# Attention edges sorted in rows of five blocks of 128 columns in place of eight

## The diff under test

A row of the attention's list has 640 columns: 80000 edges are 625 to a row and 15 pads. Merges 1 to 7 sort runs of 128, as before; merges 8 and 9 work on the first four blocks of 128, and merge 10 and each cross merge order the five blocks by a network of eight block comparisons in four levels (`FIVE`, a tuple by level of pairs of blocks and of which results go to the other buffer), followed by the seven stages within blocks. A comparison marked LOW or HIGH writes one of its results in place. The turns of a cross merge come in a group of three tiles and one of two, in place of two groups of four. The toggle by a constant moves from merge 10 to merge 1. The second edge list goes by the same steps as before.

```diff
 
 A_NODES = 5000
 A_EDGES = 80000
-A_W = 1024
+A_W = 640
+A_ROOM = 1024
+A_BLOCKS = A_W // P
...
+def row_sort_steps():
+
+    merges, cur = [], 0
+    for k in range(1, ROW_MERGE + 8):
+        steps, cross = [], k - ROW_MERGE
+        if k == 1:
+            steps.append((("toggle", 0), cur, 1 - cur))
+            cur = 1 - cur
+        if cross > 0:
+            steps.append((("enter", cross), cur, cur))
+            to = (cur + cross + 1) % 2
+            steps += [(("group", g, cross), cur, to) for g in range(GROUPS)]
+            cur = to
+        if cross >= 0:
+            to = 1 - cur if cross == 0 else cur
+            steps.append((("blocks", FIVE_AFTER_HALVES if cross == 0 else FIVE), cur, to))
+            cur = to
+        for s in reversed(range(k if cross < 0 else 7)):
+            what = ("runs", k) if k <= 7 else ("halves", k) if cross < 0 else ("ascend", None)
+            steps.append(((*what, 1 << s), cur, 1 - cur))
+            cur = 1 - cur
+        merges.append(steps)
+    return merges, cur
+
+
 GROUPS = 2
-A_MERGES, A_LAST = sort_steps(A_W)
+ROW_MERGE = 10
+
+
+BOTH, LOW, HIGH = range(3)
+FIVE = ((((0, 2), BOTH), ((1, 4), BOTH)), (((1, 3), LOW), ((2, 4), HIGH)), (((0, 1), BOTH), ((2, 3), BOTH)), (((1, 2), LOW), ((3, 4), LOW)))
+FIVE_AFTER_HALVES = ((((0, 2), BOTH), ((1, 4), BOTH)), (((1, 3), HIGH), ((2, 4), HIGH)), (((0, 1), HIGH), ((2, 3), HIGH)), (((1, 2), LOW), ((3, 4), LOW)))
+A_MERGES, A_LAST = row_sort_steps()
 G_MERGES, G_LAST = sort_steps(G_W)
-FLIP_FROM = A_W.bit_length()
+FLIP_FROM = ROW_MERGE + 1
+
+
+def flip_banks(spans):
+
+    out, bank = [], 0
+    for lo, hi in spans:
+        out.append([(bank + n, at, min(at + 512, hi)) for n, at in enumerate(range(lo, hi, 512))])
+        bank += len(out[-1])
+    return out
+
+
+A_SPANS, G_SPANS = ((0, 3 * P), (3 * P, A_W)), ((0, G_W // 2), (G_W // 2, G_W))
+A_BANKS, G_BANKS = flip_banks(A_SPANS), flip_banks(G_SPANS)
 
...
         list_nodes = rr.take(G_W, I32)
-        far_edge = list_nodes[:, A_W:].bitcast(F32)
+        far_edge = list_nodes[:, A_W:2 * A_W].bitcast(F32)
...
             sp.wait_ge(a_list_set, 1)
-            for out, src in ((d_asrc, a_key[1 - A_LAST]), (d_adst, a_key[A_LAST]), (d_adstq, list_nodes[:, 0:A_W])):
+            for out, src in ((d_asrc, a_key[1 - A_LAST][:, 0:A_W]), (d_adst, a_key[A_LAST][:, 0:A_W]), (d_adstq, list_nodes[:, 0:A_W])):
                 sp.dma_start(out.rearrange("(p j) -> p j", p=P), src.bitcast(I32)).then_inc(a_list_out, 16)
...
-            def sort_flips(merge, key):
-
-                banks = key[0].shape[1] // 512 // GROUPS
+            def sort_flips(merge, key, banks):
+
                 for what, src, dst in merge:
                     if what[0] not in ("enter", "group"):
                         continue
                     for g in range(GROUPS) if what[0] == "enter" else what[1:2]:
                         flips[0] += 1
                         pe.wait_ge(flip_in, flips[0])
-                        for blk in range(4 * banks * g, 4 * banks * (g + 1)):
-
-                            held = key[1 - (src if what[0] == "enter" else dst)]
-                            last = turn(ps[blk // 4][:, blk % 4 * P:(blk % 4 + 1) * P], held[:, blk * P:(blk + 1) * P])
-                            if blk % 4 == 3:
-                                last.then_inc(flip_done, 1)
+                        held = key[1 - (src if what[0] == "enter" else dst)]
+                        for bank, lo, hi in banks[g]:
+                            for at in range(lo, hi, P):
+                                last = turn(ps[bank][:, at - lo:at - lo + P], held[:, at:at + P])
+                            last.then_inc(flip_done, 1)
...
-            def sort_flips(merge, key):
-                per = key[0].shape[1] // 512 // GROUPS
+            def sort_flips(merge, key, spans):
                 for what, src, dst in merge:
                     if what[0] not in ("enter", "group"):
                         continue
                     for g in range(GROUPS) if what[0] == "enter" else what[1:2]:
-                        for bank in range(per * g, per * (g + 1)):
+                        for bank, lo, hi in spans[g]:
                             banks[0] += 1
                             act.wait_ge(flip_done, banks[0])
-                            nc.scalar.copy(key[dst][:, bank * 512:(bank + 1) * 512], ps[bank][:, :]).then_inc(flip_taken, 1)
+                            nc.scalar.copy(key[dst][:, lo:hi], ps[bank][:, 0:hi - lo]).then_inc(flip_taken, 1)
...
-            def sort(merge, key, filled):
-
-                cols = key[0].shape[1]
-                per = cols // GROUPS
-
-                def turned(banks):
-                    flipped[0] += banks
-                    dve.wait_ge(flip_taken, flipped[0])
-
-                def turn(banks):
-                    dve.sem_inc(flip_in, 1)
-                    flipped[1] += banks
-
+            def turned(banks):
+                flipped[0] += banks
+                dve.wait_ge(flip_taken, flipped[0])
+
+            def all_turned():
+                if flipped[0] < flipped[1]:
+                    turned(flipped[1] - flipped[0])
+
+            def turn(banks):
+                dve.sem_inc(flip_in, 1)
+                flipped[1] += banks
+
+            def enter(key, src, cross, spans, banks):
+                for g, (lo, hi) in enumerate(spans):
+                    step(ts(key[1 - src][:, lo:hi], key[src][:, lo:hi], const[:, C_TOGGLE + cross:C_TOGGLE + cross + 1], ALU.mult))
+                    turn(len(banks[g]))
+
+            def cross_merge(key, src, g, cross, spans, banks):
+                at = slice(*spans[g])
+                turned(len(banks[g]))
+                for n in range(cross):
+                    compare(key[(src + n) % 2][:, at], key[(src + n + 1) % 2][:, at], 1 << (cross - 1 - n))
+                turn(len(banks[g]))
+
+            def two_ways(s, d, k, dist, width):
+
+                n_runs = width >> k
+                room = -(-n_runs // 2) * (2 << k)
+                pat = "p (a s b h d) -> p a s b h d"
+                b_ = (1 << k) // (2 * dist)
+                sv = s[:, 0:room].rearrange(pat, s=2, b=b_, h=2, d=dist)
+                dv = d[:, 0:room].rearrange(pat, s=2, b=b_, h=2, d=dist)
+                for way in range(2):
+                    n_ = (n_runs + 1 - way) // 2
+                    lo, hi = sv[:, 0:n_, way, :, 0], sv[:, 0:n_, way, :, 1]
+                    tt(dv[:, 0:n_, way, :, 0], lo, hi, (ALU.min, ALU.max)[way])
+                    ins_ = tt(dv[:, 0:n_, way, :, 1], lo, hi, (ALU.max, ALU.min)[way])
+                step(ins_)
+
+            def sort(merge):
+
+                key = g_key
                 for what, src, dst in merge:
                     s, d = key[src], key[dst]
                     if what[0] == "toggle":
                         step(ts(d, s, const[:, C_TOGGLE + what[1]:C_TOGGLE + what[1] + 1], ALU.mult))
                     elif what[0] == "enter":
-                        for g in range(GROUPS):
-                            at = slice(g * per, (g + 1) * per)
-                            step(ts(key[1 - src][:, at], s[:, at], const[:, C_TOGGLE + what[1]:C_TOGGLE + what[1] + 1], ALU.mult))
-                            turn(per // 512)
+                        enter(key, src, what[1], G_SPANS, G_BANKS)
                     elif what[0] == "group":
-                        g, cross = what[1:]
-                        at = slice(g * per, (g + 1) * per)
-                        turned(per // 512)
-                        for n in range(cross):
-                            compare(key[(src + n) % 2][:, at], key[(src + n + 1) % 2][:, at], 1 << (cross - 1 - n))
-                        turn(per // 512)
+                        cross_merge(key, src, *what[1:], G_SPANS, G_BANKS)
                     else:
-                        if flipped[0] < flipped[1]:
-                            turned(flipped[1] - flipped[0])
+                        all_turned()
                         k, dist = what[1:]
                         if k is None:
                             compare(s, d, dist)
                         else:
-                            block = 2 << k
-                            used = -(-filled // block) * block
-                            pat = "p (a s b h d) -> p a s b h d"
-                            b_ = (1 << k) // (2 * dist)
-                            sv = s[:, 0:used].rearrange(pat, s=2, b=b_, h=2, d=dist)
-                            dv = d[:, 0:used].rearrange(pat, s=2, b=b_, h=2, d=dist)
-                            for way in range(2):
-                                lo, hi = sv[:, :, way, :, 0], sv[:, :, way, :, 1]
-                                tt(dv[:, :, way, :, 0], lo, hi, (ALU.min, ALU.max)[way])
-                                ins_ = tt(dv[:, :, way, :, 1], lo, hi, (ALU.max, ALU.min)[way])
-                            step(ins_)
```

(85 more changed lines are left out.)

## What the kernel has to compute

```python
x = x + conv(group_norm(x), mixed_circulant(weight, alphas))     # x is (32, 64, 16, 16)
t = to_tokens(x)                                                 # 8192 tokens of 64 channels
t = t + attn(layer_norm(t), k, v, edge_index)
t = t + ffn(layer_norm(t), ..., edge_index_of_262144)

def attn(q, k, v, edge_index):        # 5000 nodes, 80000 edges, 8 heads of 8
    src_idx, dst_idx = edge_index
    score = exp(clip(sum(k[src_idx] * q[dst_idx], -1) / sqrt(8), -5, 5))
    msg = v[src_idx] * score
    return segment_sum(msg, dst_idx, N) / (segment_sum(score, dst_idx, N) + 1e-6)
# ffn: graph attention over 262144 edges chooses 2 of 4 experts for each token, then the experts' MLPs
```

## Baseline

| | |
|---|---|
| median of three runs | 2711.09 us (2709.56 to 2713.98) |
| span of the profiled execution | 2708.4 us |
| VectorE (DVE) busy | 1985.4 us, 73% |
| GpSimd (POOL) busy | 1764.9 us, 65% |
| TensorE (PE) busy | 1207.7 us, 45% |
| ScalarE (ACT) busy | 540.9 us, 20% |
| chain that ended last | POOL 45%, DVE 20%, issue 17%, PE 12%, DMA 3%, ACT 2% |

### Profiler output for the unedited kernel

The page is one execution under the profiler, slowest core; times in us unless marked ns, Lnnn a source line. Parts: engine busy times, 40 slices in busy tenths (PEclk is TensorE's granted clock), DMA queues, the critical chain, the costliest instruction groups (busy, mean ns, idle before and its releaser), DMA issues.

```text
span 2708.4 us, 34097 instructions
## 1 busy us (share of the span) xinstructions
PE 1207.7 (45%) x12544; PEld 1013.0 (37%) x12544; DVE 1985.4 (73%) x3113; ACT 540.9 (20%) x640; POOL 1764.9 (65%) x1690
## 2 busy tenths in 40 slices
PE   4854200000001010000212489598888889898286
PEld 2532100000000000000102255378888888888266
DVE  7788866988878787877898520138888888888456
ACT  1011000222132222313200111212222222222221
POOL 0000477777777777777377677777777777777570
PEclk9976555555555555555555555569999989999557
DMA  9400211333232323333213716212122122221101
GB/s 299 185 0 0 75 49 61 96 103 116 83 115 83 114 84 115 102 98 100 62 25 90 78 37 177 32 9 40 25 27 37 24 40 25 39 25 24 31 9 33
DMA packets 145718, 187.41 MB, mean 69 GB/s; under 512 B 84844, under 2 KB 103982, under 8 KB 139166
## 3 DMA queue, kind: packets, MB, share of 16 engines
q1 hardware_dynamic: 91494, 121.72, 14.3%
q0 software_dynamic: 54080, 63.61, 13.8%
HBM read 97.32 MB, written 87.92 MB: 68 GB/s over the span
## 4 chain that ended last, share of the span: by engine, by line
POOL 45%; DVE 20%; issue 17%; PE 12%; DMA 3%; ACT 2%; SPq 1%; DVEq 0%; POOLq 0%; ACTq 0%
POOL arena L683 41%; DVE arena L1316 13%; DVE arena L1319 3%; PE psum L1006 3%; PE psum L889 2%; POOL d_adseed L770 2%; PE psum L967 2%; PE psum L979 2%; POOL d_qseed L707 1%; PE psum L1051 1%; PE psum L803 1%; DVE arena L1805 1%; SPq L523 1%; DVE arena L1854 1%; DMA arena<-d_gdrow 1%
## 5 line engine op out<-in xcount | busy, mean ns | idle before, releaser
L1316 DVE TENSOR_TENSOR arena<-arena 128x512 f32<-128x512 f32 (+17 forms) x1333 | 853.8, 680 | 167.4 <-ACT arena L1122 60.0
L683 POOL DMA_INDIRECT arena<-d_h,arena x668 | 694.5, 1040 | 203.5 <-issue 202.9
L683 POOL DMA_INDIRECT arena<-in_kv,arena x640 | 645.6, 1009 | 199.3 <-issue 194.1
L1006 PE MATMUL psum<-arena 128*128 128x128 bf16 x10080 | 611.2, 224 | 93.4 <-DVEq L1852 84.2
L1006 PEld LDWEIGHTS psum<-arena 128*128 128x128 bf16 x10080 | 597.0, 100 | 98.8 <-DVE arena L1319 88.0
L803 PE MATMUL psum<-arena 128*128 128x128 f32 (+3 forms) x444 | 99.9, 398 | 1128.8 <-DVEq L1393 1037.6
L803 PEld LDWEIGHTS psum<-arena 128*128 128x128 f32 (+3 forms) x444 | 78.9, 208 | 1150.9 <-DVEq L1393 1052.3
L1319 DVE TENSOR_SCALAR arena<-arena 128x512 bf16<-128x512 f16 (+9 forms) x1067 | 340.3, 377 | 70.0 <-ACT arena L1222 19.1
L1316 DVE TENSOR_TENSOR arena<-psum,arena 128x512 f32<-128x512 f32 (+2 forms) x179 | 167.1, 941 | 210.4 <-PE psum L967 202.6
L683 POOL DMA_INDIRECT arena<-d_adst,arena x40 | 54.2, 1356 | 304.4 <-DVEq L1490 292.5
L1644 DVE TENSOR_TENSOR_SCAN psum<-psum,arena 128x1024 f32<-128x1024 f32 x40 | 91.9, 2298 | 136.3 <-ACT arena L1145 135.3
(11 more groups left out here) (184 smaller groups left out, 1387.2 us busy)
## 6 DMA issues: line engine op xcount, KB each, us to landing
d_gs<-arena SPq DMA_DIRECT2D x32, 768.0 KB, 13.2
d_as<-arena SPq DMA_DIRECT2D x20, 1152.0 KB, 4.5
d_qseed<-arena SPq DMA_DIRECT2D x5, 4096.0 KB, 29.1
arena<-d_qseed SPq DMA_DIRECT2D x20, 1024.0 KB, 6.1
arena<-d_h,arena POOLq DMA_INDIRECT x668
arena<-in_kv,arena POOLq DMA_INDIRECT x640
d_adseed<-arena SPq DMA_DIRECT2D x1, 4096.0 KB, 29.9
arena<-d_adseed SPq DMA_DIRECT2D x17, 128.0 KB
```

The source lines that it names most:

```text
L683: return pool.indirect_dma_start(out, None, table, bass.IndirectOffsetOnAxis(index[:, t:t + 1], 0))
L1006: last = nc.tensor.matmul(ps[2 + turn_of(b, m)][:, k * PICK_W:(k + 1) * PICK_W], pick_hot[turn_of(b, m)][:, t, k * P:(k + 1) * P], h_split ...
L1316: return V.tensor_tensor(o, a_, b_, op)
```

## A guess before measuring

VectorE's sort of the attention list was taken to bound the kernel until GpSimd's first gather. Savings of 22, 11.5, 9 and 2.5 us summed to 45, giving 2666 us, between 2655 and 2680.

## Timing with the edit

The edit saved 1.6% of the run time.

The kernel after takes 2666.12 us (median of four runs, 2665.68 to 2667.64) against 2710.36 before (four runs): a ratio of 0.9837, interval 0.9824 to 0.9851, or 44.2 us less (1.6%). A comparison is now L1359, an operation with a constant L1362, a turn L849, ScalarE's copy back L1165, a convolution part L902 and a gather L729.

A forecast was written before the change was run, and what follows sets the result against it.

The forecast's parts named there:

- The start of the gain: Merges 1 to 10, ahead of VectorE's 12.6 us wait for the first convolution part: savings only lengthen the wait, counted as nothing.
- The in-row part: Comparisons ending each of seven cross merges: 13.25 us becomes 10.1 with waits, saving 3.2 a merge, 22 in all.
- The block network: Within each cross merge's in-row part: six operations of 256 columns and four of 128, 3.5 us.
- The operations of 128 columns: Four in each cross merge's network, estimated at 0.265 us from one start to the next.
- The comparisons on turned tiles: Cross merges: four of 256 per unit become two of 192 and two of 128, 0.4 us less, 28 times, 11.5.
- Turns, copies and toggles: Cross merges: turning and copying five tiles instead of eight, and shorter toggles, 1.3 us less a merge, 9.
- Behind the sort: End of sort to first gather, 14.6 us: operations over 1024 columns become 640, 2.5 us less.
- The room for the convolution: Under the cross merges' shorter stages: a 10.3 us convolution part still just fits; the tightest term.
- the way that the forecast named to a worse end: TensorE at half clock, 15 us convolution parts, six merges losing 5 us each, slower gathers: 2717 us; slower 0.02.
- Its other step: In the worse way, GpSimd's 1300 gathers of about 1 us get 1% slower and more.
- The gain reaches the end whole: Behind the first gather: same edge order and 20 chunks, so GpSimd's later gathers just start 45 us sooner.
- The sum of 45 us: All savings from the seven cross merges through to the first gather: 45 us.

## Afterwards

### Why the prediction was right

**The main cause.** The kernel is 44.2 us faster because the seven cross merges of the attention's sort (merges 11 to 17, those that join rows) became 43.9 us shorter: 127.1 us for 171.0. VectorE goes through them without waiting for a convolution part, and waits only for the turned tiles. GpSimd's first gather waits for the end of this sort, and everything behind it moved forward. Run the other way, with the block network done twice in each of these merges (3.30 us each, 23.1 in all), the kernel took 2688.94 us, 22.8 more.

**The start of the gain.** The forecast counted nothing for merges 1 to 10, since VectorE waits there for the first convolution part. It was right: the wait grew from 12.6 to 27.7 us and merge 11 began at 113.0 for 113.5. With merge 8 run three times in the changed kernel, 14.3 us of VectorE's work ahead of the wait, the wait fell to 12.8 us and the kernel took 2664.14 us, no longer than without.

**The in-row part.** This is the comparisons within the rows that end each cross merge. Forecast 10.1 us a merge and 22 us saved; measured 9.79, and 24.2 saved (seven times 13.25 - 9.79). The fourteen operations of 320 columns came out as forecast, 6.49 us for 6.5 (9.79 - 3.30). The block network was forecast at 3.46 us (six of 0.40 and four of 0.265) and took 3.30, and 0.1 us allowed for waits was not needed. The operations of 128 columns were the estimate that was too high: where sixteen stages of them were added to merge 8, they took 0.22 us each. In duration, an operation over 320 columns takes 489 ns, one over 128 columns 287. Fewer columns in more operations still paid: 20 operations of 512 columns became 24 with a mean of 272, and the fixed part of one (about 0.15 us, where the line through 128 and 320 columns meets zero columns) is paid only four times more. The Trainium skill gives, in "VectorE: DVE Perf Modes", section "The TRN2 errata — SBUF-src ops pay a fixed extra latency per instruction", (N + 151) / 0.96 ns for such an addition in fp32. The trace of minimum and maximum agrees: by it 320 columns are 491 ns (measured 489) and 128 are 291 (measured 287).

**The comparisons on turned tiles.** Forecast 0.4 us less for each of 28 units, 11.5; measured 1.60 us before and 1.20 after, 11.2. VectorE's comparisons on turned tiles in merge 17, seven units, before and after:

```profile
258.18 11.21 DVE L1316 TENSOR_TENSOR arena<-arena 128x256 f32<-128x256 f32 x28 [1.25 <-ACT arena L1122]
...
220.60 8.42 DVE L1359 TENSOR_TENSOR arena<-arena 128x192 f32<-128x192 f32 x28 [0.70 <-ACT arena L1165]
```

**Turns, copies and toggles.** Forecast 1.3 us a merge, 9; what is left of the 43.9 us for them is 8.5. In the last merge the opening, from the convolution's addition to the first comparison, went from 2.97 to 2.22 us, and the wait for the last tiles from 1.88 to 1.24. About 1.8 us of the 8.5 came from a faster TensorE, which the forecast didn't have: the last section shows it.

**Behind the sort.** Forecast 2.5 us less from the end of the sort to the first gather; measured 2.4 (12.2 us for 14.6).

**The room for the convolution.** Forecast: a part of 10.3 us still just fits, and this is the tightest term. It does, by a hair: the parts under merges 12 to 16 last 9.8 to 10.4 us and end 0.1 to 0.7 us before VectorE wants them, with no wait. In the kernel after, the part under merge 13, the addition that needs it, and the profile of this stretch (the granted clock is the 0.76 near its end):

```profile
149.89 10.34 PE L902 MATMUL psum<-arena 128*128 128x512 f32 x18
...
160.36 0.69 DVE L1359 TENSOR_TENSOR arena<-arena,psum 128x512 f32<-128x512 f32 x1
```

```profile
149.90:160.20 10.30, 10.30 (x21) 4.33 (x21) 9.32 (x24) 0.37 (x1) 0.00 (x0) 0.76 0.00 0
```

With 3.4 us of matmuls added to parts two to eight VectorE waited 18.0 us in six merges and the kernel took 2681.75 us, 15.6 more. So of the way that the forecast named to a worse end, the wait for a longer part was a real one, and only its condition did not come: TensorE's granted clock was 0.76 to 0.80 in these parts (0.77 to 0.87 in three of those of the kernel before), not 0.50. Its other step, gathers 1% slower and more, did not come either: the mean of 668 gathers was 1042 ns for 1040 before, that of 640 others 1013 for 1009. The 2717 us given for that way were also not its sum: six times 5 us and 1% of 1300 us make 2709.

**The gain reaches the end whole.** This step was a little off, and so was the sum ahead of it. The sum of 45 us was 46.9 at the first gather, and 42.6 at the end of the two profiled executions, 44.2 by the medians. GpSimd's busy time behind the first gather was 1762.9 us for 1758.8 before, in the same number of instructions, and its idle time there was the same (650.7 for 650.5): the loss went with gathers that lasted a little longer, and not with longer waits between them. From the first gather to the first one of the second list's sums the kernel before took 2261.4 us and the kernel after 2265.1; the same stretch was 2263.0 us with the network twice, 2263.6 with merge 8 three times and 2262.4 with the longer convolution. So 2.7 us of scatter lie between kernels with the same work there, and a loss of 1 to 2 us may be real, though the kernel before is a single trace. Why the gathers lasted longer stays open. An underestimate of 2 us ahead of the first gather, nearly all of it in the in-row part, and this loss behind it cancelled: that the time came out at 2666.12 us for the 2666 forecast is luck.

### What to carry to other kernels

Before costing a cut in work, find where the engine next waits for another: here the 15.6 us saved in merges 1 to 10 lay ahead of such a wait and brought nothing, while the seven merges behind it brought 43.9. Costs of shapes that don't occur yet can be read off the line through the shapes that do, if the fixed part of each operation is kept. Then put the shortened work beside what runs under it on the other engines: here the stages within the rows are level now with the convolution part, so in merges 12 to 16 a further cut in them should bring no more than the 0.1 to 0.7 us of room that is left in each, unless the convolution parts become shorter too or move. That was not run. The comparisons on turned tiles lie ahead of the part, and a cut there would also start the part earlier.

### What the runs showed of the hardware

The turns that open cross merges 13 to 17 ran at half clock before and at full clock after, which the forecast had not counted; those of merge 12 ran at half clock in both. TensorE's rows in merges 12 and 13 of the kernel after (start, time to the last end, count, idle before), and then the granted clock (after the busy time) of these two stretches:

```profile
128.44 1.33 PE L849 MATMUL psum<-arena 128*128 128x128 f32 x5 [3.22 <-DVEq L1435]
...
144.55 0.94 PE L849 MATMUL psum<-arena 128*128 128x128 f32 x5 [0.89 <-DVEq L1435]
```

```profile
128.40:129.80 1.40, 1.33 (x5) 0.50 0.00 0
144.50:145.60 1.10, 0.94 (x5) 1.00 0.00 0
```

In merge 12 TensorE had idled 3.22 us since the convolution part and four turns behind it, and five turns took 1.33 us at a granted clock of 0.50, 1.2 GHz. In merge 13 the part and its four turns had only just ended, 0.89 us of idling lay between, and the same turns took 0.94 us at 1.00, 2.4 GHz. VectorE's wait behind them was 1.06 and 0.70 us; before it was 1.25 in these places, at 0.50 and after 5 to 7 us of idling. With the network run twice the gaps of merges 12 to 17 were 4.1 to 6.5 us, the granted clock of these turns was 0.50 to 0.62 and the wait was back at 0.86 to 1.06 us, which is the 1.5 us by which that kernel's first gather was later than seven networks explain. Merge 13 of that kernel, its turns and their granted clock:

```profile
151.16 1.33 PE L851 MATMUL psum<-arena 128*128 128x128 f32 x5 [5.75 <-DVEq L1437]
```

```profile
151.10:152.60 1.50, 1.33 (x5) 0.50 0.00 0
```

So part of what the fewer tiles brought came from a busier TensorE: 0.36 us (1.06 - 0.70) in each of five merges, about 1.8 us. In "TensorE: Matmul & The Clock Gate" (section "Part 1: The HAM clock gate") the Trainium skill says that "the default state is throttled, and activity releases the throttle"; the trace agrees for these opening turns, with 0.50 after the 3.2 us of idling in merge 12 and 1.00 after 0.8 to 1.4 us in merges 13 to 17. A short gap alone did not bring the full clock: in merge 12 the next three turns came 1.52 us behind turns at 0.50, and ran at 0.50 too.
